# Batch 15 alone on fresh pages, four gathers a quad, and sums three quads behind

**Profiler page.** The page is one execution under the profiler, slowest core; times in us unless marked ns, Lnnn a source line. Parts: engine busy times, 40 slices in busy tenths (PEclk is TensorE's granted clock), DMA queues, the critical chain, the costliest instruction groups (busy, mean ns, idle before and its releaser), DMA issues.

```text
span 782.5 us, 12061 instructions
## 1 busy us (share of the span) xinstructions
PE 502.9 (64%) x3204; PEld 419.2 (54%) x3204; DVE 456.6 (58%) x2264; ACT 352.0 (45%) x962; POOL 389.2 (50%) x425
## 2 busy tenths in 40 slices
PE   3787557655556655442468975788888878888500
PEld 2455344433344433221368865788787878777500
DVE  6467566765566675656531634577777755346632
ACT  3465334444333443332213944567666765336400
POOL 2014466554456545556750054445555555655574
PEclk9975555555555555555557986879998887987755
DMA  8412333221233221223624543455555555754421
GB/s 229 165 69 91 106 109 105 99 93 40 97 108 109 99 98 51 86 101 113 186 69 123 152 111 87 124 135 143 150 134 147 153 140 134 178 135 126 126 60 47
DMA packets 98708, 90.60 MB, mean 116 GB/s; under 512 B 10576, under 2 KB 85456, under 8 KB 98640
## 3 DMA queue, kind: packets, MB, share of 16 engines
q1 hardware_dynamic: 85232, 64.26, 27.9%
q0 software_dynamic: 12288, 25.29, 11.7%
q10 hardware_dynamic: 1120, 0.28, 0.2%
HBM read 41.32 MB, written 48.46 MB: 115 GB/s over the span
## 4 chain that ended last, share of the span: by engine, by line
issue 26%; POOL 24%; PE 20%; another core or an unknown queue 9%; DVE 9%; ACT 9%; ACTq 1%; DVEq 0%; POOLq 0%; DMA 0%
POOL pages L447 19%; PE bank_s L1155 10%; PE bank_s L1151 3%; PE bank_q L1155 3%; PE bank_o L1155 2%; DVE xb L1095 2%; ACT pxt L511 2%; POOL rstd L437 2%; ACT d_now L511 2%; POOL empty L492 2%; ACT gu_now L511 2%; POOL p_t L492 1%; ACT s_act L672 1%; ACTq L511 1%
## 5 line engine op out<-in xcount | busy, mean ns | idle before, releaser
L492 POOL DMA_INDIRECT p_t<-results,place_i x96 | 91.1, 949 | 107.2 <-ACT s_act L672 63.5
L1155 PE MATMUL bank_s<-pxt,gu_now 128*128 128x64 f32 x768 | 111.9, 308 | 50.2 <-ACT pxt L511 38.0
L1155 PEld LDWEIGHTS bank_s<-pxt,gu_now 128*128 128x128 f32 x768 | 107.3, 224 | 56.1 <-ACT pxt L511 43.1
L492 POOL DMA_INDIRECT empty<-results,place_i x96 | 91.1, 949 | 72.9 <-issue 41.5
L447 POOL DMA_INDIRECT pages<-payload,place_i x96 | 92.9, 968 | 39.6 <-issue 27.3
L1111 DVE TENSOR_TENSOR h_t<-bank_s,s_act 64x256 f32<-64x256 f32 x128 | 54.6, 426 | 99.1 <-ACT s_act L672 74.8
L447 POOL DMA_INDIRECT pages<-payload_b,place_i x96 | 92.8, 966 | 33.0 <-issue 27.0
L437 POOL TENSOR_TENSOR rstd<-ve,minus_half 128x4 f32<-128x4 f32 (+1 forms) x21 | 18.6, 884 | 131.6 <-DVE ve L927 127.9
L672 ACT ACTIVATE s_act<-bank_s 64x512 f32<-64x512 f32 x64 | 37.8, 590 | 55.9 <-PE bank_s L1155 28.5
L533 ACT ACTIVATE p_t<-bank_s 128x512 f32<-128x512 f32 x64 | 35.6, 598 | 59.7 <-issue 28.0
L1255 PE MATMUL bank_o<-bias_h,row_h 96*128 96x256 bf16 x16 | 6.3, 394 | 79.0 <-ACT o_t L511 69.0
(11 more groups left out here) (169 smaller groups left out, 1163.3 us busy)
## 6 DMA issues: line engine op xcount, KB each, us to landing
pg<-pages SPq DMA_DIRECT2D x64, 258.0 KB
results<-y_s SPq DMA_DIRECT2D x64, 256.0 KB
pages<-empty SPq DMA_DIRECT2D x21, 774.0 KB
w_gu<-in_expert_gu SPq DMA_DIRECT2D x16, 256.0 KB
w_d<-in_expert_d SPq DMA_DIRECT2D x31, 128.0 KB
out_x<-xb SPq DMA_DIRECT2D x16, 128.0 KB
xb<-in_x SPq DMA_DIRECT2D x3, 512.0 KB, 7.5
pages<-payload,place_i POOLq DMA_INDIRECT x96
```

The costliest lines, as they stand in the source:

```text
L492: pool.indirect_dma_start(out=ys[n % YS_SLOTS][:, k, :], out_offset=None, in_=results[0:landed * QUAD * P, :], in_offset=bass.IndirectOffs ...
L1155: return pe.matmul(dst, w, v, start=True, stop=True)
```

**Timings so far.**

| | before |
|---|---|
| median of 3 runs | 790.8 us (788.42 to 792.98) |
| profiled execution: time / span | 784.29 us / 782.5 us |
| PE / DVE / ACT / POOL busy share of the span | 64% / 58% / 45% / 50% |
| chain that ended last: issue / POOL / PE | 26% / 24% / 20% |
| L492 gathers, 2 x 96: busy, mean | 182.2 us, 949 ns |
| L447 scatters, 2 x 96: busy | 185.7 us |

**Computes.**

```python
x = x + cross_attention(layernorm(x), ctx)            # 16 heads, 64 context rows
hidden = layernorm(x).reshape(-1, 128)                # 4096 tokens
shared = silu(hidden @ sg.T) * (hidden @ su.T) @ sd.T
scores = sigmoid(hidden @ gate_w.T) + gate_bias       # best 4 of 8 groups, then top 6 experts
h = silu(einsum('th,eih->eti', hidden, eg)) * einsum('th,eih->eti', hidden, eu)
routed = einsum('eti,ehi,te->th', h, ed, comb)        # comb: normalised weights of the 6 experts
x = x + shared + routed
```

**Modification.** With `SPLIT = B - 1` only batch 15 opens fresh units; `SPLIT_QUAD` goes from 50 to 53, and the first page load waits for the scatters of batches 0 to 14 instead of 0 to 13. The gathers begin at quad 15 (`FIRST_SUM`) instead of quad 9, with four beats a quad instead of three; the third and fourth beat wait for ScalarE's copies of weights. Beats are given to the tiles of batches 0 to 14 only, which ends them with quad 59 (before: they went on to quad 63, with 165 of the 192 gathers). Tile n is summed in quad 18 + 6n/4 (rounded down) instead of quad 15 + 2n, so two tiles, not seven, are summed behind the last quad. The store of a batch is issued every three quads instead of every four.

```diff
-SPLIT = B - 2
+SPLIT = B - 1
...
-FIRST_STORE = FIRST_SUM + 2 * TPB + STORE_BEHIND
-GATHERS_A_QUAD = TOPK // 2
-FIRST_BEAT = FIRST_SUM - 6
+GATHERS_A_QUAD = 4
+SUM_BEHIND = 3
+BATCH_QUADS = FILL // QUAD
+FIRST_STORE = FIRST_SUM + SUM_BEHIND + TPB + STORE_BEHIND
...
-                if q == FIRST_STORE + 2 * TPB * stored:
+                if q == FIRST_STORE + BATCH_QUADS * stored:
...
             def beat(step):
                 q, part = divmod(step, GATHERS_A_QUAD)
+                q += FIRST_SUM
+                copies = q + 2 < NQ and held(q + 2) is None
                 if part == 0:
                     pool.wait_ge(act_ready, q + 1)
                 elif part == 1:
-                    pool.wait_ge(h_ready, HALVES * (q + 1))
-                else:
                     pool.wait_ge(y_ready, q)
+                elif part == 2 and copies:
+                    pool.wait_ge(gu_upper, read_before(q + 2) + 1)
+                elif part == 3 and copies:
+                    pool.wait_ge(d_upper, read_before(q + 2) + 1)
...
-                    if GATHERS_A_QUAD * FIRST_BEAT + TOPK * n + k < GATHERS_A_QUAD * NQ:
-                        beat(GATHERS_A_QUAD * FIRST_BEAT + TOPK * n + k)
+                    if n < TPB * SPLIT:
+                        beat(TOPK * n + k)
...
             def combine_next(q):
-                n, odd = divmod(q - FIRST_SUM, 2)
-                if n >= 0 and not odd:
-                    combine(n)
+                for n in range(TPB * SPLIT):
+                    if q == FIRST_SUM + SUM_BEHIND + TOPK * n // GATHERS_A_QUAD:
+                        combine(n)
...
-            for n in range((NQ - FIRST_SUM + 1) // 2, TPB * B):
+            for n in range(TPB * SPLIT, TPB * B):
                 combine(n)
```

**Outcome.** The kernel now needs 1.0% more time.

The changed kernel takes 797.1 us (median of 10 runs, 795.22 to 802.64); the kernel before took 789.54 us beside it (10 runs). The ratio is 1.0103, 95% interval 1.0074 to 1.0133: slower by 1%. The profiled executions show the same difference: span 790.0 us against 782.5 us.

A forecast was written before the change was run, and what follows sets the result against it. The prediction took GpSimd's gathers, 1.25 us each, to bound the end and leave no slack in the quads. Its sum was 790.8 - 16.5 + 5 - 1 + 5 = 783.3 us; predicted 783, range 773 to 795.

The forecast's parts named there:

- The end: Behind the last matmul: 12 gathers at 1.25 us remain instead of 26, end about 766 instead of 782.5, minus 16.5 us.
- The pace: Over 45 quads: four gathers fill GpSimd's 5.0 us a quad, leaving no slack when a quad is late; plus 5 us.
- GpSimd's saturation: Strongest way to slower: saturated GpSimd holds every quad to 5.4 us instead of 5.0, about 796 us; slower 0.18.
- the late start of the gathers: Quads 9 to 14: they lose their gathers; minus 1 us.
- The start: First page load: it waits for batch 14's scatters, so quad 1 begins about 5 us later; plus 5 us.

**Why the prediction was wrong.**

I forecast 783 us, faster; the kernel takes 797.1 us, slower by 1.0%. The main cause of the outcome is the fourth gather in each quad: quads 17 to 63 went from 5.28 to 6.33 us, plus 48.3 us in all, because the third and fourth gather of a quad don't run beside its other work but lengthen it. With three gathers a quad instead of four, the sums and stores spaced to match and the rest of the change kept, the kernel took 796.67 us where the kernel before took 802.29 on that chip: 0.994 of it, where the change as made takes 1.010.

- The end. I said that 12 gathers instead of 26 behind the last matmul bring the end forward by 16.5 us. From the last quad's first ScalarE operation to the end it took 29.4 us instead of 47.2: minus 17.8. Right.
- The pace, the step that failed. I gave it plus 5 us, arguing that four gathers of 1.25 us fill GpSimd for 5.0 us, just the length of a quad, so that they would nearly fit beside it, with the sums as the thing delayed. They take 5.0 us, but the quad then lasts 6.5 us, with GpSimd idle for the rest. Measured with two, three and four gathers a quad: 3.94, 5.27 and 6.47 us for quads 17 to 60. What lengthens the quads is PE's word (the rise of its semaphore) for matmuls that by the records had ended up to 5 us earlier. ScalarE's waits for such late words add up in quads 17 to 63 to nothing with two, 49.8 us with three and 95.0 us with four gathers a quad, and to 54.0 us in the kernel before. In the changed kernel 12 of the 15 longest end 1.3 to 1.7 us after a row of back-to-back gathers has ended, when the last one's data have arrived. I also left out PE's clock: after the idle time of these waits PE is granted less of it (0.79 on average from 500 to 640 us, 0.87 before), and the matmuls of a quad take 0.4 us longer, a part of the 1.05 us. That the length of the row matters was shown by issuing the same gathers as six, six and none in three quads: 869.07 us. It isn't the gathered bytes (with a quarter of them: quads of 6.59 us), nor the sums (with a sixth of them: 6.45 us).
- I had named GpSimd's saturation at 5.4 us a quad, about 796 us, as the way to the other side. The time is near by luck, the mechanism is another: GpSimd is not saturated, no sum waits for it within the quads, and the quads are longer than its work. Their 48.3 us would have brought the kernel far above 796 us, had the quads before 17 not given back 23.0 us that I didn't forecast.
- The quads before 17. I gave minus 1 us to the late start of the gathers. Quad 17 started 23.0 us earlier, although the first quad started 4.5 us later. Quads 12 to 16 gave 17.5 us of it. The kernel before issued 24 gathers there, 12 in one row as soon as the first results had landed (452.6 to 467.4), under which two quads took 5.6 and 13.0 us; now there are 7. That is 1.03 us for each of 17 gathers fewer. The other 10.0 us came in quads 0 to 11, where neither kernel issues a gather.
- The start. I said plus 5 us, since the first page waits for one batch more. The first quad did start 4.5 us later, but by quad 2 the changed kernel was 2.3 us ahead. With three gathers a quad the kernel takes 0.9946 of the kernel before with the first page released early and 0.9942 with it released late: the term doesn't show in the time. What makes it up was not separated. The traces suggest the scatters, a row of indirect transfers too: before, the word for quad 2's first operation (414.27) comes 2.2 us after a row of twelve had ended (412.02); after, the last scatter had ended at 406.32.

So the sum is -23.0 + 48.3 - 17.8 = +7.5 us, the difference of the two spans. All 192 gathers are there before and after; 36 more in quads 17 to 63 cost 1.34 us each, 17 fewer before them and 19 fewer behind gave back 1.03 and 0.94 us each. Moving gathers from behind the last quad into the quads can't gain where a gather costs as much in a quad as behind it. The kernel before already showed a part of this: its quads 4 to 11, without gathers, took 3.2 to 3.9 us, those with three 5.3 us on average, with nearly as many matmuls (28 and 30 a quad).

How PE's word is held is open. That it follows the arrival of the last gather was seen, not tested. In one wait of the changed kernel PE's three semaphores (matmuls, transposes, next matmuls) rise at 621.48, 621.53 and 621.63 us, though the work behind them should end over 1.3 us; so it seems that the work was done and the word was late. The ends of matmuls are modelled, so a stall of PE itself isn't excluded. The Trainium skill, "Perfetto Trace Analysis", section "Tensor Engine Instruction (MATMUL, LD_WEIGHTS)", says that the profiler estimates a matmul's end and that the acknowledgement and the semaphore's propagation come after it; the trace agrees in that the word comes after the modelled end, here by up to 5 us. How the 48.3 us divide between late words and PE's lower clock was not separated either.

**What to carry to other kernels.**

Before work is moved to an engine that looks half idle, compare the same stage with and without that work on it: if a quad without gathers takes 3.5 us and one with three takes 5.3, they don't overlap fully, whatever the busy shares say. On a single core a wait marked "remote" can be a signal that came late: look which engine's row of work ended, and which transfer arrived, just before it. Look at the granted clock as well, since an engine that waits can also come back slower. Where such work holds the others, keep its rows short, and count its price per piece in each place before moving pieces: here the first two gathers of a quad cost 0.5 us together, the third 1.3 and the fourth 1.2.

**What the runs showed of the hardware.**

A row of indirect gathers issued back to back by GpSimd (0.94 us each, 0.30 us apart) goes with late word from PE to ScalarE: in 12 of the 15 longest waits of the changed kernel until 1.3 to 1.7 us after the row's end, with the last packet of the gathers 0.0 to 0.4 us before the word; with a row of 12 gathers a quad took 14.5 us. After 4.7 us of idle PE in such a wait the granted clock was 0.50 (1.2 GHz) and 16 matmuls took 3.68 us; around the row before the wait it was 0.98, and they took 2.10 us. A gather of 128 rows of 128 bytes takes GpSimd as long as one of 512 bytes (mean 952 and 950 ns), and slows the quads as much (6.59 and 6.47 us). From the start of the last gather to the first sum went 2.64 us in the changed kernel (780.91 to 783.55); "DMA: Bandwidth & Descriptors" of the Trainium skill, section "Anatomy of one DMA — SWDGE (gpsimd) path", gives a fixed cost of about 2.0 us for such a transfer, most of it until the write is confirmed; the 2.64 us, of which 0.94 are GpSimd's own, are of that size.
